# Layer norm applied in two halves at later units, D products at other units, and the spread of C issued ahead of the running sum, in a fused triangle-attention and 2D selective-scan kernel

### What is the reference?

```python
x = x + L0(gn(x))                                  # triangle attention
# second layer, on gn(x):
xv, z = split(x @ in_proj_w.T)
xc = silu(depthwise_conv3x3(xv) + conv_b)          # -> windows, Hilbert order, pairs of windows: L = 128
xs = stack([hilbert, transposed hilbert]) and both reversed        # K = 4
dts, Bs, Cs = split(einsum('bkdl,kcd->bkcl', xs, x_proj_w))
dt = softplus(dt_projs_w @ dts + dt_projs_b)
h_t = h_{t-1} * exp(dt_t * A) + (dt_t * u_t) * B_t                 # 16 states
y_t = sum_n h_t[n] * C_t[n]  + Ds * xs
y = sum of the four directions, back in image order
y = layernorm(y over 256 channels) * ln_w + ln_b
x = x + (y * silu(z)) @ out_proj_w.T
```

### Which lines change?

The layer norm's application (four ScalarE activations, one for each 128 positions) was one step at the end of unit 16. It becomes two steps of two activations, at units 18 and 26, each right behind the decays of the even unit (`decay(u + 2)`); each half has a semaphore step of its own, and the two `turn_back` jobs (units 19 and 35) each wait for their half. The D products on TensorE (`Ds * xs`, two matmuls each) move from units 7, 8, 9 and 10 to units 5, 7, 21 and 23. On TensorE, at an even unit that has both a `side` step and a job (`u in JOBS`), the wait for ScalarE's copy of `cps` and `spread_c(u + 2)` now stand ahead of `total(u)`; at every other unit they stay behind it.

```diff
@@ -964,7 +964,8 @@
             for k, at in enumerate((4, 10, 12)):
                 SIDE[16 * q + at] = (kind, (q + 1) % 4, k)
 
-        DS_AT, LN_AT, GATED_AT, SILU_AT = (7, 8, 9, 10), 12, 39, 40
+        DS_AT, LN_AT, GATED_AT, SILU_AT = (5, 7, 21, 23), 12, 39, 40
+        APPLY_AT = (18, 26)
 
         def fills(job):
             return not (job[1] == "conv" and job[3] < len(TAPS[job[2]]) - 2)
@@ -1178,8 +1179,7 @@
                         mm.then_inc(s_mf, 1)
                     elif what == "turn_back":
                         q = j[2]
-                        if q == 0:
-                            pe.wait_ge(s_ln, b + 1)
+                        pe.wait_ge(s_ln, b * 2 + (q + 1))
                         for f in range(2):
                             for p in range(2):
                                 mm = pe.transpose(misc[:, (2 * f + p) * P:(2 * f + p + 1) * P], yp[:, 2 * q + p, f * P:(f + 1) * P], ident[:])
@@ -1284,13 +1284,17 @@
                         if ph.has(c):
                             side(c[1], c[2], at(ph, c[0]))
                         job_of(ph, u)
-                        total(u, b)
+                        early = ph.has(c) and u in JOBS
+                        if not early:
+                            total(u, b)
                         if ph.has(c):
                             pe.wait_ge(s_ce, (at(ph, c[0]) * 4 + c[1]) * 3 + (c[2] + 1))
                         if u + 2 < UN and not c_pool(u + 2):
                             spread_c(ph, u + 2)
                         elif u + 2 == UN and not last:
                             spread_c(ph, 0)
+                        if early:
+                            total(u, b)
                         job_of(ph, u + 1)
                 n = phases(pe, body)
                 total(UN - 1, NB - 1)
@@ -1373,9 +1377,9 @@
                     act.wait_ge(s_rs, b * 2 + 1)
                     nc.scalar.activation(rstd[:], rstd[:], ACT.Exp, scale=-0.5).then_inc(s_rs, 1)
 
-                def ln_apply(b):
+                def ln_apply(q, b):
                     act.wait_ge(s_nm, b * 2 + 2)
-                    for p in range(4):
+                    for p in (2 * q, 2 * q + 1):
                         last = nc.scalar.activation(yp[:, p], yp[:, p], ACT.Identity, bias=nmr[:, p:p + 1], scale=rstd[:, p:p + 1])
                     last.then_inc(s_ln, 1)
 
@@ -1459,6 +1463,8 @@
                             decay(ph, u + 2, b)
                         elif not last:
                             decay(ph, 0, b + 1)
+                        if "post" in ph.kinds and u in APPLY_AT:
+                            ln_apply(APPLY_AT.index(u), b - 1)
                         take_of(ph, u - 1)
                         j = JOBS.get(u - 2)
                         if ph.has(j) and j[1] == "dt":
@@ -1488,8 +1494,6 @@
                         if "post" in ph.kinds:
                             if u == LN_AT + 2:
                                 rstd_of(b - 1)
-                            if u == LN_AT + 4:
-                                ln_apply(b - 1)
                             if u == LN_AT + 16:
                                 residual(b - 1)
                 n = phases(act, body)
@@ -1499,7 +1503,8 @@
                     take(end, JOBS[u], NB - 1)
                     if JOBS[u] == ("post", "unpermute", 1):
                         rstd_of(NB - 1)
-                        ln_apply(NB - 1)
+                        ln_apply(0, NB - 1)
+                        ln_apply(1, NB - 1)
                         residual(NB - 1)
```

### What did one profiled run look like?

How to read it: one execution, slowest core, us unless ns; L and a number is a source line. 1 busy time by engine, 2 the same in 40 slices (tenths; PEclk the granted TensorE clock), 3 DMA queues, 4 the chain that set the end, 5 groups by cost and what they waited for, 6 DMA issues and landing times.

```text
span 27621.2 us, 494663 instructions
## 1 busy us (share of the span) xinstructions
PE 21957.3 (79%) x145198; PEld 16882.3 (61%) x145198; DVE 25285.8 (92%) x23743; ACT 23632.0 (86%) x48522; POOL 23358.9 (85%) x10372
## 2 busy tenths in 40 slices
PE   5888588788887888887888888888788888888887
PEld 1666366666666666666666666666666666666666
DVE  7777599999999999999999999999999999999998
ACT  2677488988989988889898898888898998888988
POOL 4000399999999999999999999999999999999999
PEclk6999799999999999999999999999999999999999
DMA  4111433333333333333333333333333333333333
GB/s 148 48 46 46 150 105 106 107 105 107 106 107 107 107 106 107 106 107 105 107 106 106 106 108 105 108 104 108 105 107 105 108 104 108 106 106 107 106 107 97
DMA packets 2189148, 2868.62 MB, mean 104 GB/s; under 512 B 695002, under 2 KB 964858, under 8 KB 2177786
## 3 DMA queue, kind: packets, MB, share of 16 engines
q1 hardware_dynamic: 2181978, 2803.33, 33.0%
q10 hardware_dynamic: 4608, 33.82, 0.3%
HBM read 2667.01 MB, written 169.74 MB: 103 GB/s over the span
## 4 chain that ended last, share of the span: by engine, by line
ACT 28%; PE 25%; issue 18%; DVE 12%; POOL 4%; ACTq 1%; DVEq 1%; DMA 0%; SPq 0%; POOLq 0%
DVE hst L1530 11%; PE yps L1240 7%; ACT dbT L1420 6%; ACT dA L1398 6%; ACT dAs L1398 6%; PE dbx L1225 5%; PE misc L1140 5%; POOL hc L1607 2%; POOL dbu L1593 2%; DVE hc L1538 2%; ACT vab L1353 1%; PE misc L1159 1%; PE misc L1176 1%; PE cps L1216 1%; ACT vab L1339 1%
## 5 line engine op out<-in xcount | busy, mean ns | idle before, releaser
L1593 POOL TENSOR_TENSOR dbu<-dtu,bb 128x1024 f32<-128x1024 f32 x4096 | 9697.6, 2374 | 1209.2 <-DVE hst L1530 1208.3
L1530 DVE TENSOR_TENSOR_SCAN hst<-dA,dbu 128x1024 f32<-128x1024 f32 x4096 | 9336.8, 2279 | 778.1 <-ACT dA L1398 755.9
L1607 POOL TENSOR_TENSOR hc<-hst,cc 128x1024 f32<-128x1024 f32 x4096 | 9743.1, 2379 | 5.6 <-DVE hst L1530 3.7
L1240 PE MATMUL yps<-ident,hc 128*128 128x128 f32 x65536 | 8944.2, 283 | 328.6 <-POOL hc L1607 325.1
L1240 PEld LDWEIGHTS yps<-ident,hc 128*128 128x128 f32 x65536 | 7982.1, 147 | 1824.7 <-issue 1273.4
L1530 DVE TENSOR_TENSOR_SCAN hst<-dAs,dbx 128x1024 f32<-128x1024 f32 x3584 | 8104.2, 2261 | 63.5 <-issue 61.2
L1225 PE MATMUL dbx<-ident,dbT 128*128 128x128 f32 x28672 | 4153.0, 292 | 3329.9 <-DVE hst L1530 2975.1
L1225 PEld LDWEIGHTS dbx<-ident,dbT 128*128 128x128 f32 x28672 | 3391.2, 148 | 4750.2 <-DVE hst L1530 3639.0
L1420 ACT ACTIVATE dbT<-dtuT,bT 128x256 f32<-128x256 f32 x14336 | 6125.1, 495 | 18.2
L1398 ACT ACTIVATE dA<-dtv,aneg 128x508 f32<-128x508 f32 x8192 | 5291.6, 678 | 400.0 <-DVE hst L1530 396.1
L1398 ACT ACTIVATE dAs<-dtv,aneg 128x508 f32<-128x508 f32 x7168 | 4743.7, 710 | 531.0 <-DVE hst L1530 528.8
(11 more groups left out here) (187 smaller groups left out, 25145.4 us busy)
## 6 DMA issues: line engine op xcount, KB each, us to landing
bb<-l_bscr SPq DMA_DIRECT2D x1024, 1024.0 KB, 5.7
cc<-l_bscr SPq DMA_DIRECT2D x1024, 1024.0 KB, 5.5
bx<-l_bscr SPq DMA_DIRECT2D x1024, 256.0 KB, 6.1
xg<-xgp SPq DMA_DIRECT2D x512, 85.0 KB, 2.5
xgp<-xb ACTq DMA_DIRECT2D x32, 1032.0 KB, 9.4
xt<-in_x_dram SPq DMA_DIRECT2D x128, 256.0 KB, 2.7
l_xnT<-xo SPq DMA_DIRECT2D x128, 256.0 KB, 2.0
xn<-l_xnT SPq DMA_DIRECT2D x256, 128.0 KB, 2.1
```

Of the source, the lines that this page charges most:

```text
L1240: mm = pe.matmul(yps[:, p, f * P:(f + 1) * P], hc[:, u % HB, f * 512 + p * P:f * 512 + (p + 1) * P], ident[:], is_transpose=True, start=fi ...
L1530: nc.vector.tensor_tensor_scan(hst[:, v % 4, way], decays.rearrange("p f c -> p (f c)")[:, way], inputs.rearrange("p f c -> p (f c)")[:, way],
L1593: nc.gpsimd.tensor_tensor(to, dtu[:, step % 2], row.unsqueeze(1).to_broadcast([P, 2, 512]), ALU.mult).then_inc(s_inp, 1)
L1607: nc.gpsimd.tensor_tensor(hc[:, v % HB].rearrange("p (f c) -> p f c", f=2), hst[:, v % 4].rearrange("p (f c) -> p f c", f=2), row.unsqueez ...
```

### How long did it take before?

| | |
|---|---|
| time before, median of 3 | 27614.51 us (27614.04 to 27621.61) |
| profiled execution, its own time | 27622.95 us |
| its span | 27621.2 us |
| VectorE busy | 25285.8 us (92%) |
| ScalarE busy | 23632.0 us (86%) |
| GpSimd busy | 23358.9 us (85%) |
| TensorE matmul busy | 21957.3 us (79%) |
| mean granted TensorE clock | 0.946 |

### Faster or slower?

The kernel now needs 1.6% less time.

| | before | changed |
|---|---|---|
| time, median of 4 | 27615.59 us | 27184.89 us |
| ratio, 95% interval | | 0.9843 (0.9827 to 0.9858) |
| mean granted TensorE clock | 0.946 | 0.958 |
| interval from scan to scan, summed over one batch | 190.27 us | 186.92 us |

The kernel is 1.56% faster: 430.7 us, or 3.4 us for each of the 127 batches that carry a norm. The last row is worked out from the two traces: the mean start-to-start distance of VectorE's 64 scans over 118 batches. The difference of 3.35 us x 127 = 425 us is nearly the whole gain.

What follows compares the result with a forecast made beforehand. VectorE and GpSimd were taken as nearly full, so only stalls of VectorE's scans could go. Norm 1.6 us plus spread 1.0 us: 2.6 us x 127 batches = 330 us, giving 27285 us; range 27140 to 27510 us.

Steps and rivals of the forecast that it cites:

- The norm: Units 18 and 26: halves behind decays remove the scan's 2.09 us wait, less 0.3 to 0.6 us; counted 1.6 us.
- The spread of C: Unit 10 on TensorE: spread for unit 12 ahead of the sum, D product away, saves 1.0 of 1.65 us.
- The D products: On TensorE: moved D products other than the one ahead of the spread at unit 10, put at nothing.
- The route to slower: Nine units with side step and job: TensorE and ScalarE stall mutually, net 0.5 us a batch, 27680 us; slower 0.04.

### Why the prediction's direction and range held, and its account of TensorE did not

The forecast was 27285 us, 2.6 us saved in each of 127 batches, with 27140 to 27510 us as the range; measured were 27184.89 us, 3.4 us in each. The range is wide: every kernel with one part of the change taken back, from 27196.68 to 27324.69 us, lies in it too, and so does the kernel with the halves alone (27371.48 us), so the time alone does not tell the parts apart.

**Main cause.** The gain is idle time of VectorE's scans that vanished at two places. The norm's four activations (2.08 us on ScalarE) used to stand ahead of the decays of the even unit 20; in two halves behind decays they cost 1.48 us a batch less, and with the halves alone the kernel took 27371.48 us against 27611.7 (240 us less). Four small D products on TensorE used to stand at units 7 to 10, just ahead of and in a stretch in which it has no gap (18.00 us busy of 18.00). With them at 5, 7, 21 and 23 units 12 to 18 take about 1.4 us a batch less. With only the D products put back the kernel took 27324.69 us, 140 us above the changed one; units 12 to 18 lost 1.15 us a batch there.

**The norm: right.** Counted were 2.09 us of stall less 0.3 to 0.6 us that comes back as a later wait, 1.6 us in sum. Measured were 1.97 us less ahead of the scan of unit 20 and 0.49 us more ahead of that of unit 21: 1.48 us. The halving is what gives most of it. With the whole norm in its new place, behind the decays of unit 18, the scan of unit 21 was 0.98 us later than in the changed kernel, and the time 27298.06 us; the new place alone is worth 0.50 us.

**The spread of C: the step that failed.** VectorE waited 1.65 us for C of unit 12 in the batch that was read. The prediction laid that to TensorE's running sum for unit 10, taken to wait for GpSimd's product, and to a D product ahead of the spread; it counted 1.0 us, for putting the spread ahead of the sum and the D product elsewhere. But that sum waits for nothing: in none of 123 batches of the kernel before does TensorE idle ahead of it. In the batch that was read it follows the job ahead of it without a gap, 4.1 us after GpSimd's product had ended (15067.58 + 2.37 = 15069.95 us):

```profile
15067.58 2.37 POOL L1607 TENSOR_TENSOR hc<-hst,bx 128x1024 f32<-128x1024 f32 x1
...
15072.36 1.89 PE L1176 MATMUL misc<-yT,pbwd 128*128 128x256 f32 x8
...
15074.09 1.04 PE L1240 MATMUL yps<-ident,hc 128*128 128x128 f32 x8
...
15074.97 0.61 PE L1248 MATMUL yps<-dsd,xs 128*128 128x128 f32 x4
...
15075.41 0.38 PE L1202 MATMUL cps<-part,selc 96*128 96x512 bf16 x1
```

TensorE was the limit of the stretch, and reordering two pieces of work on an engine without a gap only chooses which consumer waits. The wait for C of unit 12 did vanish, but one of 1.07 us for C of unit 16 came in its place. With the sum put back ahead of the spread the kernel took 27196.68 us, 12 us more, within the interval, and the scans of units 12 to 18 took the same 21.8 us. That the 1.0 us counted here came near the 1.39 us measured is luck: the D products gave it, and the spread nothing that these runs can tell from zero.

**The D products: sized at nothing, but they are the second cause.** Only the one ahead of the spread at unit 10 was counted, inside the 1.0 us, and its place ahead of the spread is not what it cost: with the D products back and the spread ahead of the sum, so that the D product of unit 10 stands behind it, the stretch at full clock took 22.67 us, against 22.66 before the change. There are two terms. As work, three groups of matmuls of 0.61 us, their leaving units 8 to 10 takes 0.89 us from units 12 to 18, 22.66 to 21.77 us in batches at full clock. The other term is TensorE's clock. Before, in 77 of 123 batches it stood at half for some time between scans 6 and 11; in most of these the transposes ahead of the sum for unit 7 took 1.97 us instead of 1.09. The gate's matmul came late, ScalarE's next decays behind it, and the scan of unit 12 was 0.89 us late; units 12 to 18 took 0.82 us more in those batches. 0.82 x 77 / 123 = 0.51 us a batch. Together this is 1.40 us, against 1.39 us that the stretch lost. A part of the second term is not theirs alone: with the norm's halves and nothing else changed, 49 of 123 batches had the low clock, and why is open. That it is the product at unit 5 that keeps the clock up is shown by the kernel with them at 7, 21, 23 and 25, away from the full stretch but with none at unit 5: 82 of 123 batches had the low clock there and the time was 27259.93 us, 75 us above the changed kernel, which has none. The product adds work and shortens the idle behind it, from 2.16 to 1.78 us; which of the two counts was not separated.

The Trainium skill bears on this in "TensorE: Matmul & The Clock Gate", Part 1, where it says that "the default state is throttled, and activity releases the throttle", and that the number of slow matmuls varies between runs of one kernel. The first agrees with these traces: with more work at unit 5 the low clock there was gone in all 123 batches. For the second they show the like between the batches of one run: behind the same 2.16 us of idle the same eight transposes took 1.09 us in one batch and 1.97 us in another.

**The route to slower: did not occur.** It was that TensorE, waiting for ScalarE's copies of the shared PSUM tile ahead of the sum, and ScalarE would stall on each other (27680 us). The waits of the spread's matmuls for those copies did grow, from 139 us to 297 + 244 us over the layer, and cost no time that can be seen: with the sum ahead again they were 218 us, and the kernel was 12 us slower, not faster.

**The size.** 1.48 us for the norm and 1.39 us for units 12 to 18 make 2.87 us, against 2.6 forecast. The other 0.48 us of the 3.35 was in no term of the forecast: 0.34 us at the scans of units 24 and 30, the rest what is left of shifts of up to 0.3 us either way around the batch's end. What makes it was not tested. Nor do the parts add up singly: with only the norm put back at unit 16 the kernel took 27295.18 us, 110 us more than changed and not the 1.48 x 127 = 188 us of its own place, as 0.58 us a batch was given back at the batch's end.

### What carries over to other kernels?

A wait names the consumer that lost, not the limit: before counting on a reordering, look whether the producer has any gap in the stretch, and if it has none, count only work that leaves it. In this kernel small work that could be done anywhere paid twice: by leaving a full stretch (0.89 us a batch), and by going ahead of an idle of TensorE whose clock had often fallen behind it (0.51 us). A blocking step of 2 us between deadlines that alternate every 2 to 3 us had to be cut as well as moved: the move alone gave 0.50 us of 1.48. And a range that every part of a change taken alone would also meet does not check the reasons behind the number.

### What was not expected of the hardware?

TensorE's low clock came batch by batch in unchanged code: behind 2.16 us of idle, eight 128x128 fp32 transposes took 1.97 us in one batch and 1.09 us in another, and the scan of unit 12 started 3.0 to 3.1 us or 2.18 us behind its predecessor, with nothing between. With the D products at units 7, 21, 23 and 25, 82 of 123 batches were low; with the one at 25 at unit 5 instead, 0.61 us of matmuls ahead of that idle, which was then 1.78 us, none was. A mean over batches, such as 2.74 us ahead of that scan in the kernel before, is a mixture of two values and describes no batch.

A lower mean clock need not mean a longer time. With the norm alone put back the mean granted clock was 0.944, lower than the 0.946 of the kernel before, and the time was 27295.18 us against 27611.7.
